# A selective scan in both directions with a gating net: the sum over states made in two units instead of four, and the background work placed anew

**Trace summary.** One profiled execution on the slowest core, in us unless ns is written; L12 is line 12 of the kernel. 1 busy time (PEld: TensorE's weight loads), 2 busy tenths in 40 slices (PEclk: granted clock), 3 DMA queues, 4 the chain that ended last, 5 costly groups with the idle time before them and its releaser, 6 DMA issues.

```text
span 1068.8 us, 11375 instructions
## 1 busy us (share of the span) xinstructions
PE 830.1 (78%) x2544; PEld 325.2 (30%) x2544; DVE 914.2 (86%) x928; ACT 679.7 (64%) x1093; POOL 839.7 (79%) x401
## 2 busy tenths in 40 slices
PE   3777887877788687878879788787878968887865
PEld 1223332423233232332323233242333323233221
DVE  5289888898988989998888989889898898899984
ACT  3465667657666766757676576766676576675552
POOL 3077788887879879788788878888887887988874
PEclk9578898988989788997989889898898979899888
DMA  2634617164361824527073551707344280644600
GB/s 61 183 101 125 192 32 232 41 182 132 109 171 45 236 62 141 153 77 242 5 215 84 149 165 48 232 25 213 101 135 145 63 244 17 173 121 102 199 1 20
DMA packets 67072, 132.91 MB, mean 124 GB/s; under 512 B 12392, under 2 KB 37864, under 8 KB 67056
## 3 DMA queue, kind: packets, MB, share of 16 engines
q1 hardware_dynamic: 67056, 132.74, 44.1%
HBM read 59.30 MB, written 6.29 MB: 61 GB/s over the span
## 4 chain that ended last, share of the span: by engine, by line
issue 49%; POOL 42%; PE 4%; DVE 2%; POOLq 1%; ACT 1%; SPq 0%; DMA 0%; DVEq 0%
POOL ch L504 31%; POOL h L491 7%; POOL delta L481 3%; POOLq L24 1%; DVE h L818 1%; PE work L941 1%; PE y L907 1%; PE work L931 0%; POOL small L473 0%; PE y L915 0%; DVE h L691 0%; PE work L927 0%; PE work L945 0%; ACT h_hi L603 0%; DVE h L796 0%
## 5 line engine op out<-in xcount | busy, mean ns | idle before, releaser
L504 POOL TENSOR_TENSOR ch<-h,C_rep 128x1024 f32<-128x1024 f32 x256 | 610.0, 2396 | 171.4 <-DVE h L818 170.3
L818 DVE TENSOR_TENSOR_SCAN h<-decay,h 128x512 f32<-128x512 f32 x512 | 612.2, 1236 | 26.4 <-ACT decay L556 22.0
L556 ACT ACTIVATE decay<-d_rep,neg_A 128x512 f32<-128x512 f32 x512 | 343.8, 686 | 168.4 <-DVE h L818 166.6
L796 DVE TENSOR_TENSOR h<-u_rep,B_rep 128x1024 f32<-128x1024 f32 x192 | 230.8, 1202 | 77.4 <-PE B_rep L896 72.0
L907 PE MATMUL y<-ch,gather 128*32 128x512 f32 x1024 | 272.1, 680 | 7.2 <-POOL ch L504 7.2
L896 PE MATMUL B_rep<-bc_parts,select 64*128 64x512 f32 x256 | 106.7, 500 | 126.3 <-DVE h L796 126.1
L491 POOL TENSOR_TENSOR h<-u_rep,B_sb 128x1024 f32<-128x1024 f32 x64 | 151.4, 2365 | 36.9 <-DMA B_sb<-bc_rows 36.9
L907 PEld LDWEIGHTS y<-ch,gather 128*32 128x32 f32 x1024 | 60.3, 124 | 227.8 <-issue 202.3
L951 PE MATMUL work<-h_hi,w 128*128 128x512 f32 x256 | 107.5, 420 | 18.5 <-DVE small L778 18.5
L896 PEld LDWEIGHTS B_rep<-bc_parts,select 64*128 64x128 f32 x256 | 43.1, 210 | 206.0 <-DVE h L796 161.7
L951 PE MATMUL work<-h_lo,w 128*128 128x512 f32 x256 | 101.8, 397 | 0.0
(11 more groups left out here) (91 smaller groups left out, 628.9 us busy)
## 6 DMA issues: line engine op xcount, KB each, us to landing
d_rep<-delta SPq DMA_DIRECT2D x256, 128.0 KB, 3.1
u_rep<-u SPq DMA_DIRECT2D x256, 128.0 KB, 3.2
C_rep<-bc_rows SPq DMA_DIRECT2D x64, 512.0 KB, 4.4
B_sb<-bc_rows SPq DMA_DIRECT2D x32, 512.0 KB, 5.5
x_in<-in_x SPq DMA_DIRECT2D x8, 512.0 KB, 4.1
x_res<-in_x SPq DMA_DIRECT2D x8, 512.0 KB, 6.9
out<-x_res SPq DMA_DIRECT2D x16, 256.0 KB, 2.4
bc_rows<-bc SPq DMA_DIRECT2D x16, 128.0 KB, 1.9
```

The source lines that it names most:

```text
L504: pool.tensor_tensor(ch[:, s % NCG, :], h[:, s % NH, :], C_rep[:, t, :], ALU.mult)\
L556: act.activation(decay[:, k, :], d_rep[:, g, steps(s, k)[1]], ACT.Exp, scale=neg_A[:, d, at:at + 1])\
L796: dve.tensor_tensor(h[:, s % NH, :], u_rep[:, g, :], B_rep[:], ALU.mult).then_inc(bx_ready, 1)
L818: dve.tensor_tensor_scan(into, a, into, initial, ALU.mult, ALU.add).then_inc(scanned[k], 1)
```

**Starting point.**

| what | before |
|---|---|
| median of 3 runs | 1070.85 us (1069.38 to 1071.0) |
| the profiled execution | 1070.65 us, span 1068.8 us |
| VectorE busy | 914.2 us (86%) |
| GpSimd busy | 839.7 us (79%) |
| TensorE busy, matmuls | 830.1 us (78%) |
| ScalarE busy | 679.7 us (64%) |
| TensorE clock granted, mean | 0.879 of full speed |

**Computes.**

```python
def _selective_scan(x, x_proj_w, dt_proj_w, dt_proj_b, A_log, Dp):
    A = -jnp.exp(A_log)
    dbc = jnp.einsum('bld,nd->bln', x, x_proj_w)
    delta, Bm, Cm = jnp.split(dbc, [DT_RANK, DT_RANK + D_STATE], axis=-1)
    delta = jax.nn.softplus(jnp.einsum('blr,dr->bld', delta, dt_proj_w) + dt_proj_b)
    deltaA = jnp.exp(delta[..., None] * A)
    BX = delta[..., None] * Bm[:, :, None, :] * x[..., None]
    ...
    _, hs = jax.lax.associative_scan(comb, (deltaA, BX), axis=1)
    y = jnp.einsum('blds,bls->bld', hs, Cm)
    return y + Dp * x
...
h = jnp.concatenate([x, -x], axis=-1)
h = s0 * _conn_dense(k0, h)
h = jax.nn.relu(h) * 2
h = s1 * _conn_dense(k1, h)
h = jax.nn.relu(h) * 2
h = s2 * _conn_dense(k2, h)
...
xn = _layernorm(x, axis=-1)
s = _L0_attn_ref(xn, ...)
g = _silu(_L0_ffn_ref(xn, ...))
x = x + s * g
```

**Change tried.** The sum over states covers two units instead of four, and stands at the end of every odd step, behind the other work of that step on TensorE, instead of ahead of it in every fourth step. In `body`, the second half of the rows of B and C for the forward pass moves behind the logarithm, with a part of the net ahead of it; for the backward pass these rows come two units earlier, and parts of the net and the store change places with them. Some steps of `AT` move by one or two units with them. In the opening, the first layer of the net of batch 0 moves from before unit 0 to units 0 to 2, and the loads of the first replicated blocks alternate. The loads of C and B for the next direction start two units later.

```diff
-        (1, (22, 23), "BC", 0, 1), (1, (23,), "log", 0, 0), (1, (23,), "log", 0, 1),
-        (0, (24, 24, 24, 24), "net1", 2, 1), (0, (25, 25, 25, 25), "net1", 3, 1), (0, (26, 26, 27, 27), "net2", 0, 1),
+        (0, (22, 22, 22, 22), "net1", 2, 1), (1, (23,), "log", 0, 0), (1, (23,), "log", 0, 1), (1, (24, 25), "BC", 0, 1),
+        (0, (25, 25, 25, 25), "net1", 3, 1), (0, (26, 26, 27, 27), "net2", 0, 1),
...
-        (1, (U + 1,), "delta", 1, 0), (1, (U + 2,), "delta", 1, 1), (1, (U + 3, U + 3, U + 3, U + 4), "net1", 0, 0),
-        (0, (U + 5,), "store", 0, 0), (0, (U + 5,), "store", 0, 1), (1, (U + 5, U + 6), "BC", 1, 0),
-        (1, (U + 6, U + 7), "BC", 1, 1), (1, (U + 7,), "log", 1, 0), (1, (U + 7,), "log", 1, 1),
-        (1, (U + 8, U + 8, U + 8, U + 8), "net1", 1, 0)]
+        (1, (U + 1,), "delta", 1, 0), (1, (U + 2,), "delta", 1, 1), (1, (U + 3, U + 4), "BC", 1, 0),
+        (1, (U + 4, U + 4, U + 4, U + 4), "net1", 0, 0), (1, (U + 5, U + 6), "BC", 1, 1),
+        (0, (U + 6,), "store", 0, 0), (0, (U + 6,), "store", 0, 1), (1, (U + 7,), "log", 1, 0),
+        (1, (U + 7,), "log", 1, 1), (1, (U + 8, U + 8, U + 8, U + 8), "net1", 1, 0)]
...
-        exp_0=20, small_0=21, constants=21, store_bc_0=24, log1p_0=23, softplus_0=24, u_0=27, silu=28,
-        gate_y=U + 3, exp_1=U + 4, small_1=U + 5, skip_term=U + 6, softplus_1=U + 8, store_bc_1=U + 8)
-
-    start = [(1, {"net0": tuple(min(u, UNITS - 2) for u in units), "BC": (25, 25) if units[0] < U else units}
-              .get(step, units), step, arg, half) for ahead, units, step, arg, half in body if ahead == 1]
+        exp_0=20, small_0=21, constants=24, store_bc_0=26, log1p_0=23, softplus_0=24, u_0=27, silu=28,
+        gate_y=U + 3, exp_1=U + 5, small_1=U + 6, skip_term=U + 5, softplus_1=U + 8, store_bc_1=U + 8)
+
+    start = [(1, {"net0": ((U, U), (U, U + 1), (U + 1, U + 1), (U + 2, U + 2))[arg],
+                  "BC": (24 + half, 24 + half) if arg == 0 else units}.get(step, units), step, arg, half)
+             for ahead, units, step, arg, half in body if ahead == 1]
...
-                after(sp, ch_ready, GROUPS * (phase - 1) + GROUPS - PAIR + 2 * t + 2)
+                after(sp, ch_ready, GROUPS * (phase - 1) + GROUPS - PAIR + 2 * max(t, 1) + 2)
...
-                            if k == 11 + 2 * t:
+                            if k == max(13, 11 + 2 * t):
...
-                            load_first_blocks(0, 0)
-                            load_first_u(0, 0)
+                            after(sp, delta_ready, 1)
+                            spread_block(d_rep, delta, 0, d_rep_loaded)
+                            after(sp, u_ready, 1)
+                            spread_block(u_rep, u, 0, u_rep_loaded)
+                            spread_block(d_rep, delta, 1, d_rep_loaded)
+                            spread_block(u_rep, u, 1, u_rep_loaded)
...
-                after(pool, summed, UNITS // QUADS * b + (s - NCG) // QUADS + 1)
+                after(pool, summed, UNITS // 2 * b + (s - NCG) // 2 + 1)
...
-                if s % GROUPS == GROUPS - PAIR + 1 and followed:
+                if s % GROUPS == GROUPS - PAIR + 3 and followed:
...
-                after(dve, summed, UNITS // QUADS * (b + 1))
+                after(dve, summed, UNITS // 2 * (b + 1))
...
-                    for m in range(s - QUADS + 1, s + 1):
+                    for m in (s - 1, s):
...
-                    if s % QUADS == 3 and (now and s - 4 < UNITS or following and s - 4 >= UNITS):
-                        sum_states(*((i, s - 4) if s - 4 < UNITS else (i + 1, s - 4 - UNITS)))
...
+                    if s % 2 == 1 and (now and s - 4 < UNITS or following and s - 4 >= UNITS):
+                        sum_states(*((i, s - 4) if s - 4 < UNITS else (i + 1, s - 4 - UNITS)))
```

**Estimate beforehand.** VectorE was taken to bound the kernel, busy 914 of 1069 us. Terms: 1070.9 - 12 - 25 - 3 - 3 = 1028 us, stated as 1032 because removed waits often reappear on the next engine; range 1008 to 1056 us.

**Outcome.** Change in run time: -0.83%.

| | before | after |
|---|---|---|
| median | 1070.92 us (4 runs, 1069.38 to 1072.03) | 1062.86 us (4 runs, 1059.07 to 1063.01) |
| ratio | | 0.9917, 95% interval 0.9892 to 0.9942 |
| profiled execution, its span | 1070.65, 1068.8 us | 1059.07, 1057.2 us |
| TensorE clock granted, mean | 0.879 | 0.875 |

The kernel became faster by 8 us, where 39 us were forecast. The profiled execution after is the fastest of its four, so the two spans differ by more (11.6 us) than the medians.

A forecast was written before the change was run, and what follows sets the result against it.

The forecast's parts named there:

- rows of B: VectorE's steady wait for replicated B, 6.5 us a batch, falls to 5 as half sums even TensorE's load: 12 us gained.
- The 3 us feared at unit 18: Behind the late turn at unit 17, the half sum precedes unit 18's replication: about 3 us of wait expected there.
- The prediction's own way to a slower kernel: Half sum delays three replications a batch by 2 us each, small_1 holds the logarithm as now: about 1085 us; slower 0.12.
- Logarithm and decay: VectorE's waits, 45 us together, 5.7 a batch, blamed on ScalarE's two-part rows; 2.5 a batch left, 25 us gained.
- The fear that the GpSimd product small_1: On GpSimd, small_1 comes a unit later and may hold the second logarithm for about 1 us.
- Last sum and opening: Last sum of 5.64 us halves, gaining 2.8 us; opening's first replication no longer delayed by batch 0's net, counted 3 us.

**Why the prediction was wrong, and what was right in it.**

**The main cause.** The half sum was put behind the other TensorE work of its step, so directly ahead of the next replication of B, for which VectorE waits. Where the work ahead of it ends late, VectorE waits for the half sum too. With the half sum at the start of its step, and nothing else altered, the kernel took 1014.25 us instead of 1062.86 us. Moving the one half sum of step 17, which stands behind the turn (the transposes of the next batch's input), took the kernel to 1033.74 us and the wait at the next unit from 3.1 to 3.3 us in a steady batch to nothing. So 49 us were lost to the place of the sum. The clock has a part in them that was not separated: at units 18 and 26 the half sum took 2.90 and 2.92 us, with a granted clock of 0.61 and 0.54 in these stretches, against 1.91 us where it ran at the full clock.

**The step that failed: rows of B, forecast 12 us won, 20 us lost.** The prediction held that half a sum (about 2 us) ahead of each replication, instead of a whole one (4.43 us) ahead of every second, evens the load of TensorE, and let the steady wait for B fall from 6.5 to 5 us a batch. Outside the opening it rose from 52.4 to 72.4 us over the whole kernel. The 3 us feared at unit 18, behind the turn, were there (23.9 us over the batches, 8.5 before). What failed is that everywhere else the half sum was weighed by the mean load, and not by what ends late just ahead of it. Missed was the wait at unit 26, 21.7 us over the batches and none before. There the rows of B and C, moved behind the logarithm, first wait 2.15 us for its PSUM bank, then 1.14 us for ScalarE; the net and the half sum follow at nearly half the clock (0.54 granted), and the replication comes last. With those rows put back ahead of the logarithm alone, the kernel took 1036.39 us. The prediction's own way to a slower kernel, that the half sum delays three replications a batch by 2 us each, was right in kind: the steady waits stand mainly at units 16, 18 and 26, with 58 us over the batches where these units had 17 us before. Its 1085 us did not come, because the waits for logarithm and decay went all the same.

**Logarithm and decay: forecast 25 us won, about 24 us won, for a wrong reason.** Their waits together fell from 45.5 us to 21.7 us. The prediction put them down to ScalarE being held by the two-part rows of B and C, and the gain to these rows standing apart from the logarithm. But with the sum alone changed, and the rows where they had been, both waits were gone (0.6 and 0.7 us were left); and with the new order and the old sum the wait for the logarithm went, while the one for the decay grew to 41.0 us. Before, the whole sum (5.32 us) stood between the two products of the rows, ScalarE waited 2.90 us for the second, and the logarithm stood behind it. That this term came out near its number is luck.

**The fear that the GpSimd product small_1, a unit later, would hold the logarithm was groundless:** VectorE waited for GpSimd's product once, for 1.1 us, in the opening.

**Last sum and opening: forecast 2.8 and 3 us.** VectorE's last wait fell from 8.17 to 6.05 us, so 2.1 us; this size was about right. The opening started unit 0 13.2 us earlier (38.0 for 51.2 us), and had lost all but 1.5 us of it by unit 8. Its 3 us are not shown: the kernel with the rows put back, which has the new opening, and the one with the sum alone changed, which has the old, start batch 1 within 0.2 us of each other.

**The parts do not add up.** With the sum alone changed, the kernel took 1035.85 us; the new order and opening alone took 1066.45 us; both together took 1062.86 us. The forecast added the terms as if each were taken from the same kernel. That its 39 us are near to what the sum alone brings (35 us) is luck too, and its range had no room for one part cancelling the other.

**What to carry to other kernels.**

On an engine that works in program order, the place of a piece within its step counts as much as its length: put work whose inputs are long ready (here a sum over units some four steps old) ahead of work that waits for another engine, and not between that work and the result that the bounding engine waits for. When a step is moved in a list that shares buffers in turn, look up whose buffer it inherits. Before adding up the gains of a change with several parts, check each wait of the new order in the place where it ends last; a mean load does not show it.

**What the runs showed that was not expected.**

The steady batch time comes in levels. Three kernels with quite different waits, the one before, the whole change, and the new order with the old sum, take 126.3 us a batch; three others, the sum alone changed, the forward rows put back, and the half sum of step 17 put first, take 122.9 us; in the kernel with the half sums all first, two batches take 122.8 to 123.6 us, and then they take 119.2 and 119.8 us in turn, 119.5 us in the mean. The three levels lie evenly, 3.4 us apart. In the new order with the old sum, batches 2 to 6 all lie between 126.27 and 126.30 us. In the kernels on one level, the waits of VectorE sum to nearly the same, at different units (12.9 us in a batch of before; some 15 and 11 us in turn, so about 13 in the mean, in the whole change). TensorE's granted clock falls in the stretches where it waited (0.54 at unit 25), and products then take 0.43 instead of 0.23 us, so a batch's time and the clock may depend on each other. The mean clock of a batch does not give the level by itself: it is 0.92 with the sum alone changed and 0.90 with the rows put back, both at 122.9 us. That the levels come from the clock was not tried and stays open. Whatever makes them, a wait that is removed can bring nothing, or a whole level, so the gains measured for single moves hold in this kernel only. That the place of the half sum cost the 49 us does not rest on it.
